# Reading x feature-major from memory and computing the queries and keys of six tiles while the weights load

## The diff under test

The host also gives x feature-major (`xt`), and the POOL queue reads each tile of it straight into `xpt`, where matmuls use it in place; the transposes of x and their copies are gone. The rows of x for the residual are read as before. The weights Wq, Wk, Wv and Wg are laid out by chunks of 512 output columns and, with Wo, read in 16 pieces, each with its own semaphore. Tiles 0 to 5 are read ahead of the second half of Wq. Their 12 chunks of queries and 12 of keys are computed as the pieces of Wq and Wk land; those of tiles 1 to 5 are kept in the slots of `xpt` of tiles 6 to 15, whose x is read once they have been used, between the expert tables. In the loop, tiles 1 to 5 have no chunks of queries and keys, and from tile 6 on they stand where they stood. The diff, cut to its core:

```diff
+NPRE = 6
...
+        def q_count(n, i):
+            return i * NPRE + n + 1 if n < NPRE else 2 * n + i + 1
+
         def q_bank(n, i):
-            return PAH[i] if n == 0 else PAH[1]
+            return PAH[(q_count(n, i) - 1) % 2] if n < NPRE else PAH[1]
+
+        def k_bank(n, i):
+            return PAH[(q_count(n, i) - 1) % 2]
 
         def v_bank(n, c):
-            return PAH[0] if n > 0 and c == 3 else PAH[c % 2]
+            return PAH[0] if n >= NPRE and c == 3 else PAH[c % 2]
+
+        def q_place(n):
+            return xpt[:, cs(4 + 2 * n, 1024)] if 0 < n < NPRE else q2
+
+        def k_place(n):
+            return xpt[:, cs(5 + 2 * n, 1024)] if 0 < n < NPRE else kr
+
+        def x_chunk(n, c):
+            return xpt[:, n * 1024 + c * 128:n * 1024 + c * 128 + 128]
...
                     e.wait_ge(s["v_xp"], t)
                 else:
-                    e.wait_ge(s["v_xt"], 1)
+                    e.wait_ge(s["p_v"], 1)
                 e.dma_start(out=xf, in_=x_h[cs(t), :]).then_inc(s["x_in"], 16)
...
-            e.dma_start(out=xpt[:, 0:1024], in_=x_h[0:128, :]).then_inc(s["xb0"], 16)
-            e.dma_start(out=W1[:, 0:8192], in_=wq_h, max_dma_last_dim=8192).then_inc(s["c_wq"], 16)
-            e.dma_start(out=W1[:, 8192:16384], in_=wk_h, max_dma_last_dim=8192).then_inc(s["c_wk"], 16)
-            e.dma_start(out=W1[:, 16384:32768], in_=wv_h, max_dma_last_dim=8192).then_inc(s["c_wv"], 16)
-            e.dma_start(out=W2[:, :], in_=wg_h, max_dma_last_dim=8192).then_inc(s["c_wg"], 16)
-            e.dma_start(out=xpt[:, 1024:2048], in_=x_h[128:256, :]).then_inc(s["xb1"], 16)
-            e.dma_start(out=W3[:, :], in_=wo_h, max_dma_last_dim=8192).then_inc(s["c_wo"], 16)
-            e.dma_start(out=xpt[:, 2 * 1024:8 * 1024].rearrange("p (a c) -> p a c", c=1024),
-                        in_=x_h[2 * 128:8 * 128, :].rearrange("(a p) c -> p a c", p=128)).then_inc(s["xb2"], 16)
-            e.dma_start(out=xpt[:, 8 * 1024:16 * 1024].rearrange("p (a c) -> p a c", c=1024),
-                        in_=x_h[8 * 128:16 * 128, :].rearrange("(a p) c -> p a c", p=128)).then_inc(s["xb8"], 16)
-            for ee in range(NE):
+
+            def x_feat(n):
+                e.dma_start(out=xpt[:, cs(n, 1024)], in_=xt_h[:, cs(n, 1024)]).then_inc(s[f"xb{n}"], 16)
+
+            def w_piece(dst, base, src, i, cols, sem):
+                e.dma_start(out=dst[:, base + i * cols:base + (i + 1) * cols], in_=src[:, cs(i, cols)],
+                            max_dma_last_dim=8192).then_inc(sem, 16)
+
+            def table(ee):
                 rows = slice(ee * 128, (ee + 1) * 128)
                 e.dma_start(out=wit[rows, 0:8192], in_=win_h[rows, :],
                             max_dma_last_dim=8192).then_inc(s["c_tab"], 16)
@@ -295,12 +311,38 @@
                             in_=bin_h[ee:ee + 1, :].broadcast_to([128, 1024])).then_inc(s["c_tab"], 16)
                 e.dma_start(out=wot[rows, 8192:WROW],
                             in_=bout_h[ee:ee + 1, :].broadcast_to([128, 1024])).then_inc(s["c_tab"], 16)
+
+            def x_late(n):
+                e.wait_ge(s["p_qt"], n + 1)
+                e.wait_ge(s["p_kt"], n + 1)
+                e.wait_ge(s["v_kd"], n + 1)
+                x_feat(4 + 2 * n)
+                x_feat(5 + 2 * n)
+
+            x_feat(0)
+            w_piece(W1, 0, wq_h, 0, 4096, s["c_wq0"])
+            for n in range(1, NPRE):
+                x_feat(n)
+            w_piece(W1, 0, wq_h, 1, 4096, s["c_wq1"])
+            for i in range(2):
+                w_piece(W1, 8192, wk_h, i, 4096, s[f"c_wk{i}"])
+            for i in range(4):
+                w_piece(W1, 16384, wv_h, i, 4096, s[f"c_wv{i}"])
+            for i in range(4):
+                w_piece(W2, 0, wg_h, i, 4096, s[f"c_wg{i}"])
+            for i in range(4):
+                w_piece(W3, 0, wo_h, i, 4096, s[f"c_wo{i}"])
+            table(0)
+            x_late(1)
+            table(1)
             e.wait_ge(s["c_const"], 128)
             for t in range(NT):
+                if 2 + t < NPRE:
+                    x_late(2 + t)
+                if 2 + t < NE:
+                    table(2 + t)
                 e.wait_ge(s["v_pos"], t + 1)
-                e.wait_ge(s["v_kd"], min(t + 3, NT))
-                e.wait_ge(s["p_kt"], min(t + 3, NT))
-                if t >= NT - 1:
+                if t > 0:
                     e.wait_ge(s["p_tk"], t)
...
-            def xt(n):
-                e.wait_ge(s[XB[n]], 16)
-                if n == 1:
-                    e.wait_ge(s["v_xt"], 1)
-                if n >= 2:
-                    e.wait_ge(s["v_og"], 4 * (n - 2) + 4)
-                tr8(PDT, xpt, n * 1024).then_inc(s["p_xt"], 1)
-
             def gk(n):
-                e.wait_ge(s["v_xt"], n + 1)
+                if n >= NPRE:
+                    e.wait_ge(s[f"xb{n}"], 16)
                 if n == 1:
                     e.wait_ge(s["a_d"], 1)
                 if n == 2:
@@ -389,7 +424,7 @@
                 if n >= 3:
                     e.wait_ge(s["v_rk"], n - 2)
                 for c in range(8):
-                    e.matmul(GK, xfm[:, cs(c)], wgk[:, cs(c, 4)], start=(c == 0), stop=False)
+                    e.matmul(GK, x_chunk(n, c), wgk[:, cs(c, 4)], start=(c == 0), stop=False)
...
-            def chunk(dst, W, base, stride):
+            def chunk(dst, n, W, base):
                 for c in range(8):
-                    i = e.matmul(dst, xfm[:, cs(c)], W[:, base + c * stride:base + c * stride + 512],
+                    i = e.matmul(dst, x_chunk(n, c), W[:, base + cs(c, 512).start:base + cs(c, 512).stop],
                                  start=(c == 0), stop=(c == 7))
                 return i
 
             def q(n, i):
-                if n > 0 and i == 0:
+                if n < NPRE and q_count(n, i) > 2:
+                    e.wait_ge(s["a_q"], q_count(n, i) - 2)
+                elif n >= NPRE and i == 0:
                     e.wait_ge(s["v_v"], 4 * n + 2)
-                elif n > 0:
+                elif n >= NPRE:
                     e.wait_ge(s["a_q"], 2 * n + 1)
-                chunk(q_bank(n, i), W1, i * 512, 1024).then_inc(s["p_q"], 1)
+                chunk(q_bank(n, i), n, W1, i * 4096).then_inc(s["p_q"], 1)
 
             def k(n, i):
-                if n > 0 and i == 0:
+                if n < NPRE and q_count(n, i) <= 2:
+                    e.wait_ge(s["a_q"], 2 * NPRE - 2 + q_count(n, i))
+                elif n < NPRE:
+                    e.wait_ge(s["v_k"], q_count(n, i) - 2)
+                elif i == 0:
                     e.wait_ge(s["v_v"], 4 * n + 4)
-                elif n > 0:
+                else:
                     e.wait_ge(s["a_q"], 2 * n + 2)
-                else:
-                    e.wait_ge(s["a_q"], 1 + i)
-                chunk(PAH[i], W1, 8192 + i * 512, 1024).then_inc(s["p_k"], 1)
+                chunk(k_bank(n, i), n, W1, 8192 + i * 4096).then_inc(s["p_k"], 1)
 
             def v(n, c):
+                if n == 0:
+                    e.wait_ge(s[f"c_wv{c}"], 16)
                 if n == 0 and c < 2:
-                    e.wait_ge(s["v_k"], 1 + c)
+                    e.wait_ge(s["v_k"], 2 * NPRE - 1 + c)
                 elif n == 1 and c < 2:
                     e.wait_ge(s["a_g"], 3 + c)
                 elif c < 2:
                     e.wait_ge(s["v_res"], 2 * (n - 2) + 1 + c)
                 else:
-                    e.wait_ge(s["v_v"], 4 * n + c - (1 if c == 2 or n == 0 else 0))
-                chunk(v_bank(n, c), W1, 16384 + c * 512, 2048).then_inc(s["p_v"], 1)
+                    e.wait_ge(s["v_v"], 4 * n + c - (1 if c == 2 or n < NPRE else 0))
+                chunk(v_bank(n, c), n, W1, 16384 + c * 4096).then_inc(s["p_v"], 1)
 
             def g(n, c):
-                if n == 0 and c < 2:
-                    e.wait_ge(s["v_v"], 3 + c)
+                if n == 0:
+                    e.wait_ge(s[f"c_wg{c}"], 16)
+                if n < NPRE and c < 2:
+                    e.wait_ge(s["v_v"], 4 * n + 3 + c)
                 elif c < 2:
                     e.wait_ge(s["v_k"], 2 * n + 1 + c)
                 else:
                     e.wait_ge(s["a_g"], 4 * n + c - 1)
-                chunk(PAH[c % 2], W2, c * 512, 2048).then_inc(s["p_g"], 1)
+                chunk(PAH[c % 2], n, W2, c * 4096).then_inc(s["p_g"], 1)
...
-                elif h == 1 and t < NT - 1:
-                    e.wait_ge(s["v_xt"], t + 2)
-                elif h == 1:
+                elif h == 1 and t > 0:
...
-            e.wait_ge(s["c_const"], 128)
-            xt(0)
+            e.wait_ge(s["xb0"], 16)
+            e.wait_ge(s["c_wq0"], 16)
+            for n in range(NPRE):
+                if n > 0:
+                    e.wait_ge(s[f"xb{n}"], 16)
+                q(n, 0)
             e.wait_ge(s["c_small"], 48)
             e.wait_ge(s["v_init"], 1)
             gk(0)
+            e.wait_ge(s["c_wq1"], 16)
+            for n in range(NPRE // 2):
```

(125 more changed lines are left out.)

## The computation

```python
q = (x @ Wq).reshape(B, N, NH, DK).transpose(0, 2, 1, 3)   # Wq, Wk: 1024 x 1024
k = (x @ Wk).reshape(B, N, NH, DK).transpose(0, 2, 1, 3)
v = (x @ Wv).reshape(B, N, NH, DV).transpose(0, 2, 1, 3)   # Wv, Wg: 1024 x 2048
gk = jax.nn.log_sigmoid((x @ Wgk + bgk).transpose(0, 2, 1)) / GLN
o = _chunk_simple_gla(q, k, v, gk)       # decayed causal attention with a running state S per head
g = (x @ Wg).reshape(B, N, NH, DV)
on = o * jax.lax.rsqrt(jnp.mean(o * o, axis=-1, keepdims=True) + EPS) * gnorm_w
attn = (on * (g * jax.nn.sigmoid(g))).reshape(B, N, NH * DV) @ Wo
x = _layernorm(x + attn)
# ffn: softmax router, top 2 of 8 experts, gelu(x @ w_in[e] + b_in[e]) @ w_out[e] + b_out[e]
x = _layernorm(x + ffn(x))
```

## Where the time went without the edit

| | before |
|---|---|
| median of 3 runs | 1168.93 us (1167.83 to 1168.94) |
| profiled execution | 1169.65 us |
| its span, slowest core (core 1) | 1168.1 us |
| spans of the eight cores | 1145.8 to 1168.1 us |
| PE (TensorE matmul) busy | 941.8 us, 81% |
| DVE (VectorE) busy | 568.5 us, 49% |
| ACT (ScalarE) busy | 435.0 us, 37% |
| matmuls of `chunk` (L411) | 1536 matmuls, 363.0 us, 386 ns each |

### One profiled run, no edit

How to read it: one execution, slowest core, us unless ns; L and a number is a source line. 1 busy time by engine, 2 the same in 40 slices (tenths; PEclk the granted TensorE clock), 3 DMA queues, 4 the chain that set the end, 5 groups by cost and what they waited for, 6 DMA issues and landing times.

```text
span 1168.1 us, 18945 instructions; the slowest of 8 cores (1145.8 to 1168.1 us)
## 1 busy us (share of the span) xinstructions
PE 941.8 (81%) x5698; PEld 483.6 (41%) x5698; DVE 568.5 (49%) x1402; ACT 435.0 (37%) x865; POOL 257.0 (22%) x293
## 2 busy tenths in 40 slices
PE   2328999999999999999999974699969996996300
PEld 1113454455455545554555431255535553552100
DVE  2103656655666566556655664243424432342486
ACT  1103454545454545454545450122212221221276
POOL 9000001110111011101110112453323432221383
PEclk9768999999999999999999996699989998998755
DMA  9999999999999999980000195232593238108396
GB/s 148 167 166 167 149 122 100 119 128 114 116 119 122 125 106 129 119 113 29 1 28 29 45 327 168 64 95 78 159 404 96 73 105 327 55 28 298 135 275 237
DMA packets 48913, 157.31 MB, mean 135 GB/s; under 512 B 13936, under 2 KB 14192, under 8 KB 46256
## 3 DMA queue, kind: packets, MB, share of 16 engines
q0 software_dynamic: 34272, 110.43, 55.4%
q1 hardware_dynamic: 14544, 45.67, 11.8%
HBM read 342.98 MB, written 60.56 MB: 345 GB/s over the span
## 4 chain that ended last, share of the span: by engine, by line
PE 65%; DMA 10%; DVE 6%; issue 5%; ACT 5%; another core or an unknown queue 3%; DVEq 2%; ACTq 2%; POOL 1%; POOLq 0%; SPq 0%
PE PA L411 24%; PE PA L518 7%; DMA BIG<-wit,WORK 5%; PE PC L711 5%; PE PD L712 5%; PE T L372 4%; PE PA L687 3%; PE PA L689 3%; DMA BIG<-wk 3%; PE PB L687 2%; PE PB L689 2%; DMA WORK<-x 2%; DVEq L930 1%; ACT BIG L889 1%
## 5 line engine op out<-in xcount | busy, mean ns | idle before, releaser
L411 PE MATMUL PA<-BIG,WORK 128*128 128x512 bf16 x1536 | 363.0, 386 | 40.5 <-DMA BIG<-wv 18.4
L411 PEld LDWEIGHTS PA<-BIG,WORK 128*128 128x128 bf16 x1536 | 148.8, 100 | 204.7 <-issue 54.4
L306 POOL TENSOR_SCALAR WORK<-iota_s,pk 128x128 bf16<-128x128 bf16 x32 | 19.3, 604 | 627.1 <-DVE pk L1084 626.3
L518 PE MATMUL PA<-BIG,WORK 128*128 128x512 bf16 x512 | 123.1, 385 | 1.1 <-DVE BIG L1235 1.0
L711 PE MATMUL PC<-BIG,WORK 128*128 128x512 bf16 x312 | 118.2, 379 | 1.4 <-ACT WORK L884 1.4
L712 PE MATMUL PD<-BIG,WORK 128*128 128x512 bf16 x312 | 118.2, 379 | 0.0
L880 ACT ACTIVATE WORK<-WORK 128x1024 bf16<-128x1024 f32 x39 | 41.2, 1057 | 186.8 <-DVE WORK L1269 186.8
L687 PE MATMUL PA<-BIG,WORK 128*128 128x512 bf16 x160 | 66.7, 417 | 20.6 <-DMA BIG<-wit,WORK 20.6
L323 POOL DMA_INDIRECT BIG<-wot,WORK x39 | 38.6, 991 | 200.1 <-DVE WORK L1284 199.3
L687 PE MATMUL PB<-BIG,WORK 128*128 128x512 bf16 x152 | 60.3, 397 | 9.8 <-DMA BIG<-wit,WORK 9.8
L1283 DVE TENSOR_TENSOR WORK<-PC,BIG 128x512 bf16<-128x512 f32 x39 | 27.0, 692 | 83.5 <-PE PD L712 83.5
(11 more groups left out here) (220 smaller groups left out, 1559.1 us busy)
## 6 DMA issues: line engine op xcount, KB each, us to landing
wit<-win POOLq DMA_DIRECT2D x8, 2048.0 KB, 311.4
wot<-wout POOLq DMA_DIRECT2D x8, 2048.0 KB, 328.3
yrow<-WORK SPq DMA_DIRECT2D x39, 256.0 KB, 2.0
out<-BIG SPq DMA_DIRECT2D x16, 512.0 KB, 4.9
WORK<-x SPq DMA_DIRECT2D x15, 512.0 KB, 13.8
BIG<-wit SPq DMA_DIRECT2D x3, 2304.0 KB, 9.4
BIG<-wot SPq DMA_DIRECT2D x3, 2304.0 KB, 16.4
BIG<-wv POOLq DMA_DIRECT2D x1, 4096.0 KB, 56.2
```

Source lines behind the costliest of these rows:

```text
L411: i = e.matmul(dst, xfm[:, cs(c)], W[:, base + c * stride:base + c * stride + 512], start=(c == 0), stop=(c == 7))
L518: i = e.matmul(PAH[half], ogT[:, cs(cc)], W3[:, cc * 1024 + half * 512:cc * 1024 + half * 512 + 512], start=(cc == 0), stop=(cc == 15))
```

## Forecast, written ahead of the run

Bounds: arrival of weights until 97 us, then TensorE in the loop, busy 97.7 of 100 us. Terms -34.5 - 6.3 + 1.5 + 2.5 + 5 = -32 gave near 1137 us; forecast 1136 us, range 1124 to 1152 us.

## Timing with the edit

New time over old: 0.9745, so faster.

| | before | after |
|---|---|---|
| median, 8 runs of each on one chip | 1168.37 us (1165.44 to 1170.41) | 1138.62 us (1136.5 to 1139.69) |
| ratio after to before | | 0.9745, 95% interval 0.9732 to 0.9758 |
| span of core 0 / core 1, the two slowest, in the profiled execution | 1163.0 / 1168.1 us | 1137.2 / 1136.7 us |

The kernel is 29.8 us faster. The page of after, of its slowest core (core 0); the last line is the group of all matmuls of `chunk`, with busy time, mean ns of one, and idle time ahead of them.

A forecast was written before the change was run, and what follows sets the result against it.

The forecast's parts named there:

- the wait for Wo: First output projection: Wo lands 8 us later, the projection is due about 8 us earlier and may wait 1 to 4 us.
- 34.5 us of TensorE leave the loop, less 5 us that VectorE no longer hides: Loop, tiles 1 to 5: 20 chunks leave, 34.5 us saved; VectorE's norm, decays and masks lose 5 us in all.
- The transposes of x, 6.3 us: Transposes of x and a few short waits on their copies leave the path: 14 x 0.45 = 6.3 us saved.
- The loading, 1 to 2 us longer: Loading: x ahead of Wv and Wg delays them 8 us, gates by pieces; end at 98 instead of 96.8 us.
- Nothing behind the loop changes: After the loop: the change was claimed to alter nothing there.
- The side that would have made it slower: Loop: late reads of tiles 6 to 15 or residual rows cost 40 us, near 1177 us; chance of slower 0.05.

## Afterwards

### Why the prediction was right, and which terms were off

Forecast was 1136 us in 1124 to 1152; measured 1138.6 us. The main cause of the gain is that 20 chunks of queries and keys left a loop in which TensorE is the limit, for a stretch in which it stood waiting for weights. With these chunks put back into the loop and nothing else changed, the kernel took 1167.1 us, at a ratio of 0.9955 to the kernel before, against 0.9745 with the chunks moved: some 24.5 of the 29.8 us. With two of the five tiles relieved of their chunks the ratio was 0.9856, 11.6 us less than with none.

The forecast of 32 us less was met within 1 us at the first matmul of the experts on core 1 (33.0 us), but in part by luck: the light tiles, those without queries and keys, lost 2.6 us more than forecast, and the wait for Wo, put at 2.5 us more, turned into 1.0 us less. Term by term:

- **34.5 us of TensorE leave the loop, less 5 us that VectorE no longer hides.** The direction was right, the loss was taken too small: 5 us forecast, 7.6 us measured. Between none and all five tiles relieved the loop of core 1 shrinks by 5.5 us in tile 0 and 21.4 us in the next four, 26.9 us in all, so 7.6 us of the 34.5 are not kept, 1.5 a tile. Most of it is visible as idle time of TensorE, 2.4 us in a light tile and 1.2 us in a tile of the kernel before. The forecast named VectorE's norm, decays and masks; the two waits that are new belong to other work of VectorE, the gated output and the update of the state, which two transposes on TensorE need (0.5 and 0.6 us a tile).
- **The transposes of x, 6.3 us.** Held. The last 11 tiles of the loop, which kept all their chunks, are 4.9 us shorter, and with nothing computed early the loop is shorter than before by 1.1 us in four tiles and 2.0 us in tile 0. That is 8.0 us, but 1.0 us of it is a wait for Wo that went for another reason, and about 1.3 us falls in tile 10, which before took 40.0 us where the one ahead of it took 38.7, and in which VectorE waited 1.9 us for rows of x. Some 5.7 us are left for the transposes.
- **The loading, 1 to 2 us longer.** Held, at 1.7 us on core 1 (96.4 to 98.1) and 1.6 us in the mean of the six cores whose records are whole (96.9 to 98.5). Both its parts are there: the last weight ahead of the loop landed 8.2 us later, and the gates behind it took 3.0 us instead of 9.4. The first part, for 1.25 MB of x ahead of the weights, was also measured by itself: with nothing computed early, the kernel was 8.2 us faster when x was read behind the weights.
- **1 to 4 us of waiting for Wo at the first output projection.** This step failed. It took the scaling of Wo, which VectorE does once the weight is there, to be set by the landing, and that landing to be 8 us later. The instructions of the scaling in both traces, before and then after:

```profile
L1235 DVE TENSOR_SCALAR BIG<-BIG,gnw_s x16: 480/482/484, 128.6 to 134.5; 128x1024 bf16<-128x1024 bf16 x16
```

```profile
L1278 DVE TENSOR_SCALAR BIG<-BIG,gnw_s x16: 477/478/480, 124.0 to 129.9; 128x1024 bf16<-128x1024 bf16 x16
```

  The scaling starts 4.6 us earlier, not later. In both kernels VectorE goes straight from the instruction ahead of it into the scaling: it reaches it in its own order, behind its work on the keys of the next tile, and the waits for those keys are gone. Wo had landed before that in both, on core 1 at 113.8 us before (asked for at 7.7 us, then the 106.1 us of the first line below) and its last piece at 119.6 us after. That is 5.8 us later and not 8, as one of the five tiles of x had been read ahead of Wo already. Before, TensorE waited 1.0 us for the scaling (second line), after not at all, though its first output projection came 5.8 us sooner (129.4 instead of 135.2 us; the forecast had 8).

```profile
BIG<-wo POOLq DMA_DIRECT2D x1, 4096.0 KB, 106.1
...
PE PA L518 <- DVE BIG L1235: 1.0, 1, 1.0
```

- **Nothing behind the loop changes.** Not so on core 0. At the first matmul of the experts core 1 is 33.0 us ahead; at the end it is 31.4 us ahead, and core 0, 31.0 us ahead at the experts, ends 25.8 us ahead. On core 1 the combining took 90.6 us instead of 85.2, on core 0 the experts 342.6 us instead of 338.0. The experts of core 1 took 340.2 to 346.6 us in the six kernels traced, which do the same work there, so a cost of the change can't be told from scatter; where these few us went stays open.
- **The side that would have made it slower.** Its first half, reads of tiles 6 to 15 that come too late behind whole expert tables, did not come about: they took 36 to 123 us to land, and TensorE waited for none of them on any core. Its second half, rows of the residual that land late, exists and is small. Core 0 has it in tile 5 of the loop, which takes 41.0 us where the next ones take 38.3; on core 6, with a wait of 3.1 us for the rows, it takes 40.6 us. The wait on core 0 (us, times, longest), and the same rows in the chain of waits there (start us, us):

```profile
DVE WORK L1055 <- DMA WORK<-x: 3.4, 1, 3.4
```

```profile
255.59 16.40 DMA WORK<-x
```

  The rows of x are asked for when the tile before has been normed. They take about as long to land as before (14.8 us in the median on core 0 from 100 to 515 us, 14.3 us before), but a light tile leaves 33 us for them instead of 39. The Trainium skill ("DMA: Bandwidth & Descriptors", section "Issuing engines are not separate DMA queues") says that transfers started by different engines share the same 16 DMA engines and interleave. The trace agrees: in this stretch these engines are busy all the time with what the POOL queue asked for, the expert tables above all (share 1.02 from 161 to 262 us), and from 520 to 640 us, when the tables have landed (share 0.07), the same rows take 3.4 to 4.9 us.

### What to carry to other kernels

Where a kernel waits for weights at its start and is bound by TensorE later, move later products that need only the first weights into the wait, and count the price of the inputs they need ahead of the other weights (here 8.2 us for 1.25 MB, of which taking the weights by pieces won back 6.4 us). What leaves a loop bound by TensorE need not come out whole: here it also hid other engines, and 1.5 of 6.9 us a tile were not kept. What is put into the gap must not need an engine that is late: with the first two chunks of gates moved into it the ratio rose from 0.9745 to 0.9801, as TensorE then waited 2.4 us a tile for ScalarE to take the gates away. Before a delay is charged to a landing, look at what the consumer did just ahead of it; its own order may be what sets the start.

### What the runs showed of the hardware

A chunk of eight matmuls took 1.73 us in the loop and 3.0 to 3.5 us when it stood alone behind each piece of a weight: the granted clock was 0.79 from 70 to 98 us, after 1.00 in the busy 25 us ahead. The lines are of core 1 of the changed kernel (stretch, its length, busy time and count of PE, PEld, DVE, ACT, POOL; granted clock, DMA share, GB/s).

```profile
45.00:70.00 25.00, 23.88 (x123) 11.09 (x121) 11.45 (x20) 2.48 (x3) 0.00 (x0) 1.00 1.04 169
70.00:98.00 28.00, 14.85 (x44) 4.98 (x42) 1.38 (x2) 3.08 (x4) 0.00 (x0) 0.79 1.03 179
```

The 0.79 is a mean over the two levels, 1.2 and 2.4 GHz, and TensorE had waited 2.6 to 3.7 us before each of these chunks. The Trainium skill ("TensorE: Matmul & The Clock Gate", section "HAM oscillation — how this bites in real kernels") describes bursts of matmuls with waits for the next operand between them, each of which starts cold; the trace agrees, with 3.02 us for the last chunk against 1.73 us. While a piece took longer to land than its chunk to compute, TensorE waited again after each, so a faster chunk would have gained nothing there; at the last one, which the loop waits for, the difference of 1.3 us is an estimate of the cost.
